# Split norms of a two-layer cross-attention kernel: high part and whole value both scaled from PSUM, with new orders on every engine

**Trace summary.** The page is one execution under the profiler, slowest core; times in us unless marked ns, Lnnn a source line. Parts: engine busy times, 40 slices in busy tenths (PEclk is TensorE's granted clock), DMA queues, the critical chain, the costliest instruction groups (busy, mean ns, idle before and its releaser), DMA issues.

```text
span 141.9 us, 3422 instructions; the slowest of 8 cores (140.6 to 141.9 us)
## 1 busy us (share of the span) xinstructions
PE 132.2 (93%) x1220; PEld 109.2 (77%) x1220; DVE 109.7 (77%) x252; ACT 91.7 (65%) x175; POOL 66.0 (47%) x119
## 2 busy tenths in 40 slices
...
GB/s 109 168 310 314 254 256 348 326 333 256 23 0 2 5 0 0 5 0 0 0 5 0 0 2 5 0 0 0 5 0 0 7 0 5 0 0 5 0 2 74
DMA packets 2768, 9.99 MB, mean 70 GB/s; under 512 B 448, under 2 KB 768, under 8 KB 2112
## 3 DMA queue, kind: packets, MB, share of 16 engines
...
q10 hardware_dynamic: 80, 0.05, 0.1%
...
## 4 chain that ended last, share of the span: by engine, by line
PE 63%; DVE 13%; DMA 13%; SPq 4%; issue 3%; ACT 1%; POOL 0%; ACTq 0%; DVEq 0%
PE banks L1178 16%; DMA raw<-in_w_dram 13%; PE banks L1489 8%; PE banks L1192 7%; PE banks L1506 5%; PE banks L1409 5%; PE banks L1299 4%; PE banks L1518 3%; PE banks L1275 2%; PE banks L1241 2%; PE banks L1344 2%; SPq L1048 2%; DVE negmax_of L1852 2%; DVE ext L1992 2%; PE banks L1312 1%
## 5 line engine op out<-in xcount | busy, mean ns | idle before, releaser
L1192 PE MATMUL banks<-filler 128*128 128x128 f32 x122 | 20.5, 306 | 1.0 <-DVE filler L1707 1.0
L1852 DVE TENSOR_REDUCE negmax_of<-banks 128x4 f32<-128x1024 f32 x16 | 19.2, 1217 | 0.4
L1192 PEld LDWEIGHTS banks<-filler 128*128 128x128 f32 x122 | 17.3, 211 | 2.8 <-DVE filler L1707 1.0
L1105 POOL TENSOR_TENSOR xs<-xs,rows 128x256 f32<-128x256 f32 x16 | 11.4, 732 | 17.2 <-DVE lo_b L1814 8.5
L1076 POOL TENSOR_TENSOR rstd<-meanvar,half 128x2 f32<-128x2 f32 (+1 forms) x10 | 6.6, 656 | 22.7 <-DVE meanvar L1789 22.7
L1676 ACT ACTIVATE probs<-banks 128x1024 f32<-128x1024 f32 x16 | 15.2, 1031 | 1.4 <-PE banks L1344 1.4
L1990 DVE TENSOR_REDUCE ext<-raw 128x1 f32<-128x1024 f32 (+2 forms) x10 | 12.1, 1207 | 1.3 <-DMA raw<-in_w_dram 1.3
L1992 DVE TENSOR_REDUCE ext<-raw 128x1 f32<-128x1024 f32 (+2 forms) x10 | 11.9, 1204 | 0.0
L1119 POOL TENSOR_TENSOR hid_lo<-hid,hid_hi 128x256 fp32r<-128x256 f32 x16 | 11.4, 738 | 1.0 <-ACT hid_hi L1694 1.0
L1689 ACT ACTIVATE hid<-banks,vec 128x256 f32<-128x256 f32 x16 | 7.2, 472 | 6.9 <-PE banks L1178 6.9
L1113 POOL TENSOR_TENSOR w_lo<-w,w_hi 128x512 fp32r<-128x512 f32 x8 | 10.0, 1285 | 3.4 <-ACT w_hi L1543 3.4
...
## 6 DMA issues: line engine op xcount, KB each, us to landing
...
```

What stands on the lines that cost most here:

```text
L1105: nc.gpsimd.tensor_tensor(xs[:, T * b + t, :], xs[:, T * b + t, :], rows[:, r, :], ALU.add).then_inc(S(f"biased{b}"), 1)
L1192: nc.tensor.matmul(o[:, 0:WARM_N], filler[:], filler[:], start=True, stop=True)
L1852: nc.vector.tensor_reduce(negmax_of[:, g, t, 4 * qd:4 * qd + 4].rearrange("p (h par) -> p par h", par=2), o.rearrange("p par (h k) -> p pa ...
```

**Old kernel.**

| | us |
|---|---|
| runs of the kernel before | 143.59 median (143.07 to 146.49, 3 runs) |
| the profiled execution | 143.66 |
| its slowest core, core 1, first to last instruction | 141.9 |
| the other seven cores | 140.6 to 141.5 |

**Task.**

```
# layer 0
x = x + (attn(LN1(x) @ Wq, LN2(y) @ Wkv) @ Wproj + bproj)            # norms a1, a2
x = x + gelu(LN3(x) @ W1 + b1) @ W2 + b2                             # norm a3
# layer 1, linear(x, w) = x @ fake_quant(w).T
x = x + linear(self_attn(LN(x)), o1)                                 # norm b1
x = x + linear(cross_attn(LN(x), ctx), o2)                           # norm b2
h, gate = split(linear(LN(x), ff1));  x = x + linear(h * gelu(gate), ff2)   # norm b3
# LN(x) = (x - mean) * rsqrt(var + 1e-5) * g + b
```

**Modification.** Three parts. (1) `lt` and `lh` of the norms a3, b1 and b3 are replaced by `hi` and `whole`: two instructions with the same scale and bias, both from PSUM, one writing the rounded tile, the other the whole one, neither waiting for the other. The engines are the same as before (tables HIGH_BY and WHOLE_BY). The PSUM pair is now freed by `ll`, and the users of the low part wait for that; `mhi` waits for the two `hi` of each half. (2) All four lists are new. (3) The planner's arrival times of the first loads are other numbers; no DMA is moved.

```diff
-BY_ACT = ["lt:b1", "out2:xa"]
+BY_ACT = ["out2:xa"]
+
+HIGH_BY = {"a3": (ACT_, DVE_), "b1": (ACT_, ACT_), "b3": (ACT_, DVE_)}
+WHOLE_BY = {"a3": (ACT_, DVE_), "b1": (ACT_, ACT_), "b3": (ACT_, DVE_)}
...
-                elif name == "lh":
-                    n = rest[0]
-                    drained(act, (f"lt:{n}:{rest[1]}", b))
+                elif name in ("hi", "whole"):
+                    n, f = rest[0], int(rest[2])
                     c_, w = columns(n, rest[1])
-                    f_ = slice(0, F if f"lt:{n}" in BY_ACT else 1)
-                    nc.scalar.copy(hi_t[n, b][:, f_, c_], full_t[n, b][:, f_, c_]).then_inc(S(f"hi_{n}{b}_{ACT_}"), 1)
...
+                    o = filled(act, (f"lt:{n}:{rest[1]}", b))
+                    to = (hi_t if name == "hi" else full_t)[n, b]
+                    nc.scalar.activation(to[:, f, c_], o[:, f, 0:w], ACT.Identity, bias=col(f"{n}_b", f),
+                                         scale=col(f"{n}_g", f)).then_inc(S(f"{name}_{n}{b}_{f}_{rest[1]}"), 1)
...
+                    nc.vector.tensor_scalar(to[:, f, c_], o[:, f, 0:w], col(f"{n}_g", f), col(f"{n}_b", f), ALU.mult,
+                                            ALU.add).then_inc(S(f"{name}_{n}{b}_{f}_{rest[1]}"), 1)
...
-                    dve.wait_ge(S(f"hi_{n}{b}_{half_of(f'lt:{n}', f)}"), int(rest[1]) + 1)
+                    dve.wait_ge(S(f"hi_{n}{b}_{f}_{rest[1]}"), 1)
+                    dve.wait_ge(S(f"whole_{n}{b}_{f}_{rest[1]}"), 1)
                     nc.vector.tensor_tensor(lo_t[n, b][:, f, c_], full_t[n, b][:, f, c_], hi_t[n, b][:, f, c_].bitcast(F32),
-                                            ALU.subtract).then_inc(S(f"lo_t_{n}{b}"), 1)
+                                            ALU.subtract).then_inc(release((f"lt:{n}:{rest[1]}", b)), 1)
```

The lists, cut to the stretches that the prediction speaks of. DVE, the opening; behind a3; behind b1; the end:

```diff
-        set:section set:sel ctxz ln:a1:0 ctxa ln:a1:1 lz:a1:0 set:mask lt:a1:0 ln:a1:0' ln:a1:1' ck:xa q:xa:0 lz:a1:0'
+        set:sel set:mask ln:a1:0 ctxz ln:a1:1 ctxa lz:a1:0 lt:a1:0 set:section ln:a1:0' ln:a1:1' ck:xa q:xa:0 lz:a1:0'
...
-        stats:2:0 out3:xa:0 ln:a3:0 out3:xa:1 ln:a3:1 out1:xa:1' out1:xa:0' lz:a3:0 stats:3:0 lt:a3:0 lh:a3:0
+        stats:2:0 out3:xa:0 ln:a3:0 out3:xa:1 ln:a3:1 out1:xa:0' out1:xa:1' lz:a3:0 hi:a3:0:1 whole:a3:0:1 ll:a3:0:1
...
-        acc0:0' acc0:1' ln:b1:0' q:sa:0 k:sa:0 ln:b1:1' k:sa:1 stats:5:0 lz:b1:0' max:sa:0:0:1 max:sa:0:0:0 q:sa:1
-        max:sa:0:1:0 ll:b1:0:1' ll:b1:0:0' max:sa:0:1:1 max:sa:0:2:0 k:sa:0' max:sa:0:2:1 max:sa:0:3:0 max:sa:0:3:1
+        ll:b1:0:1 acc0:0' acc0:1' ln:b1:0' ln:b1:1' q:sa:0 k:sa:0 k:sa:1 stats:9:0 lz:b1:0' max:sa:0:0:0 max:sa:0:0:1
+        q:sa:1 ll:b1:0:0' ll:b1:0:1' max:sa:0:1:0 max:sa:0:1:1 max:sa:0:2:0 max:sa:0:2:1 k:sa:0' max:sa:0:3:0
```

ACT around b1, the exponentials and b3:

```diff
-        hhi:6' mlp0:7' mlp0:4' hhi:4' hhi:7' lt:b1:0 level:0 ctx:xb lh:b1:0 level:1 q:sa:0 k:sa:0 k:sa:1 stk:q:0
+        hhi:4' mlp0:7' mlp0:6' hhi:6' mlp0:5' hhi:7' hhi:5' level:0 whole:b1:0:0 hi:b1:0:1 hi:b1:0:0 whole:b1:0:1
+        level:1 level:2 q:sa:0 k:sa:0 k:sa:1 stk:q:0 stk:k:0 stk:k:1 stk:q:1 q:sa:1 hi:b1:0:1' hi:b1:0:0'
...
-        level:19 table:tanh lt:b3:0 lt:b3:1 lh:b3:0 lh:b3:1 mlp1:0 mlp1:2 mlp1:3 hid:0 mlp1:1 hid:2 hid:3 mlp1:4 hid:1
+        exp:xb:1:1 val:xb:0:1 val:xb:1:1 out2:xb:0 level:16 out2:xb:1 level:17 level:18 table:tanh level:19 hi:b3:0:0
+        hi:b3:1:0 whole:b3:0:0 whole:b3:1:0 mlp1:0 mlp1:3 hid:0 mlp1:1 hid:3 mlp1:5 mlp1:2 mlp1:4 hid:5 hid:1 hid:2
```

PE through the self attention, and behind b3:

```diff
-        exp:sa:1:1 val:sa:0:2 neg:sa:2 exp:sa:1:2 max:sa:1:3:1 exp:sa:1:3 val:sa:0:3 spread:1 exp:sa:2:0 exp:sa:2:1
-        exp:sa:2:2 neg:sa:3 exp:sa:2:3 val:sa:1:0 val:sa:1:1 val:sa:1:2 val:sa:1:3 exp:sa:3:0 exp:sa:3:1 exp:sa:3:2
-        exp:sa:3:3 val:sa:2:0 val:sa:2:1 val:sa:2:2 val:sa:2:3 val:sa:3:0 val:sa:3:1 val:sa:3:2 val:sa:3:3 ck:xb
+        exp:sa:2:1 exp:sa:2:2 neg:sa:3 val:sa:1:0 val:sa:1:1 val:sa:1:2 exp:sa:2:3 exp:sa:3:0 exp:sa:3:1 val:sa:1:3
+        val:sa:2:0 val:sa:2:1 exp:sa:3:2 exp:sa:3:3 val:sa:2:2 val:sa:2:3 val:sa:3:0 val:sa:3:1 val:sa:3:2 val:sa:3:3
+        out3a:sa:0 out3a:sa:1 out3:sa:0 ck:xb out3:sa:1 cv:xb lt:b2:0 q:xb:0 lt:b2:1 max:xb:1:0 max:xb:0:0 kq:xb:0:0
...
-        out3:xb:1 lt:b3:0 lt:b3:1 mhi:0 mhi:2 mlp1:0 mhi:3 mlp1:2 mhi:1 mlp1:3 mlp1:1 mhi:5 mhi:4 mlp1:4 mhi:7 mlp1:5
+        out3:xb:1 lt:b3:0 lt:b3:1 mhi:0 mhi:5 mhi:1 mhi:3 mlp1:0 mlp1:3 mhi:2 mlp1:1 mlp1:2 mlp1:5 mhi:4 mlp1:4 mhi:6
+        down1:0:1 mhi:7 mlp1:7 mlp1:6 down1:0:0 down1:1:1 down1:1:0 down1:2:0 down1:2:1 down1:3:0 down1:3:1 down1:4:1
```

POOL before the norm b1 (ten `hlo` ahead of `scal:0:1` instead of nine, three instead of four between it and `scal:0:3`):

```diff
-        ln:a3:0' hlo:3 hlo:0 hlo:1 lb:a3:0' hlo:4 hlo:2 hlo:6 hlo:7 hlo:5 hlo:0' scal:0:1 hlo:2' hlo:3' hlo:5' hlo:1'
-        ln:b1:0 scal:0:3 hlo:4' hlo:6' hlo:7' int:0 int:1 ln:b1:0' lb:b1:0' int:2 int:3 int:4 int:5 set:vx set:neg
...
+        ln:a3:0' hlo:0 hlo:7 hlo:2 lb:a3:0' hlo:4 hlo:3 hlo:6 hlo:5 hlo:3' hlo:0' scal:0:1 hlo:2' hlo:1' hlo:4'
+        ln:b1:0 scal:0:3 hlo:5' hlo:6' hlo:7' int:0 int:1 int:2 ln:b1:0' set:vx int:3 lb:b1:0 set:neg int:4 int:5
```

More of the change, by code:

```diff
@@ L591 @@
-        out3a:sa:0 out3:sa:0 out3a:sa:1 out3:sa:1 cv:xb lt:b2:0 q:xb:0 lt:b2:1 max:xb:1:0 max:xb:0:0 q:xb:1 neg:xb:0
-        kq:xb:0:0 kq:xb:1:0 max:xb:1:1 max:xb:0:1 exp:xb:1:0 exp:xb:0:0 kq:xb:1:1 neg:xb:1 val:xb:1:0 val:xb:0:0
-        exp:xb:1:1 kq:xb:0:1 exp:xb:0:1 out1:xb:0 val:xb:1:1 val:xb:0:1 out2:xb:0 out1:xb:1 out3:xb:0 out2:xb:1
-        out3:xb:1 lt:b3:0 lt:b3:1 mhi:0 mhi:2 mlp1:0 mhi:3 mlp1:2 mhi:1 mlp1:3 mlp1:1 mhi:5 mhi:4 mlp1:4 mhi:7 mlp1:5
-        mhi:6 mlp1:6 mlp1:7 down1:0:1 down1:0:0 down1:1:1 down1:1:0 down1:2:0 down1:2:1 down1:3:1 down1:3:0 down1:4:0
@@ L596 @@
-        down1:4:1 down1:5:0 down1:6:0 down1:7:0 down1:5:1 down1:6:1 down1:7:1
+        ctx:xa lt:a1:0 ck:xa q:xa:0 cv:xa max:xa:0:1 max:xa:1:0 lt:a1:0' max:xa:0:0 max:xa:1:1 q:xa:0' neg:xa:0
+        kq:xa:0:1:0 max:xa:1:1' max:xa:0:0' max:xa:0:1' exp:xa:0:1:0 max:xa:1:0' kq:xa:1:1:0 exp:xa:1:1:0 kq:xa:0:0:0
+        exp:xa:0:0:0 kq:xa:1:0:0 exp:xa:1:0:0 neg:xa:0' val:xa:0:0 val:xa:1:0 kq:xa:0:0:0' exp:xa:0:0:0' out1:xa:1
+        out1:xa:0 kq:xa:1:0:0' exp:xa:1:0:0' kq:xa:0:1:0' exp:xa:0:1:0' kq:xa:1:1:0' exp:xa:1:1:0' out2:xa:0
@@ new lines @@
+        val:xa:0:0' val:xa:1:0' out3:xa:0 out3:xa:1 out1:xa:0' out1:xa:1' ctx:xb out2:xa:0' lt:a3:0 out3:xa:0'
+        out3:xa:1' mlp0:1 mlp0:7 mlp0:2 mlp0:0 mlp0:6 mlp0:5 mlp0:3 lt:a3:0' down0:0 mlp0:4 down0:1 down0:2 mlp0:3'
+        mlp0:2' mlp0:0' ext:0 mlp0:1' spread:0 down0:3 down0:4 down0:5 down0:6 mlp0:4' down0:7 mlp0:6' mlp0:7'
+        down0:0' down0:1' mlp0:5' down0:2' down0:3' lt:b1:0 down0:4' down0:5' down0:6' down0:7' q:sa:0 k:sa:0 k:sa:1
+        stk:q:0 stk:q:1 stk:k:0 stk:k:1 q:sa:1 max:sa:0:0:0 lt:b1:0' max:sa:0:0:1 max:sa:0:1:0 stk:q:2 stk:k:2 stk:q:3
@@ L597 @@
+        down1:0:1 mhi:7 mlp1:7 mlp1:6 down1:0:0 down1:1:1 down1:1:0 down1:2:0 down1:2:1 down1:3:0 down1:3:1 down1:4:1
+        down1:4:0 down1:5:0 down1:5:1 down1:6:0 down1:7:0 down1:6:1 down1:7:1
     """,
     ACT_: """
-        table:start ctx:xa lt:a1:0 q:xa:0 cv:xa lt:a1:0' whi:3 whi:0 whi:1 q:xa:0' neg:xa:0 whi:4 whi:2 exp:xa:0:1:0
-        whi:6 exp:xa:1:0:0 whi:7 exp:xa:0:0:0 exp:xa:1:1:0 neg:xa:0' val:xa:0:0 val:xa:1:0 exp:xa:0:0:0' whi:5
-        exp:xa:0:1:0' exp:xa:1:0:0' out2:xa:0 exp:xa:1:1:0' val:xa:0:0' val:xa:1:0' out2:xa:0' lt:a3:0 lh:a3:0
@@ L602 @@
-        table:gelu mlp0:0 mlp0:3 hhi:0 hhi:3 mlp0:1 hhi:1 mlp0:2 lt:a3:0' lh:a3:0' mlp0:4 mlp0:5 hhi:4 hhi:5 hhi:2
-        mlp0:7 mlp0:6 hhi:6 mlp0:3' hhi:7 mlp0:0' hhi:0' mlp0:5' mlp0:2' hhi:3' hhi:5' hhi:2' mlp0:1' hhi:1' mlp0:6'
-        hhi:6' mlp0:7' mlp0:4' hhi:4' hhi:7' lt:b1:0 level:0 ctx:xb lh:b1:0 level:1 q:sa:0 k:sa:0 k:sa:1 stk:q:0
-        stk:k:0 stk:q:1 level:2 stk:k:1 q:sa:1 lt:b1:0' lh:b1:0' stk:q:2 stk:k:2 level:3 stk:q:3 k:sa:0' level:4
-        stk:k:3 level:5 stk:k:0' stk:k:1' level:6 k:sa:1' table:exp v:sa v:sa' stk:k:3' stk:k:2' level:7 exp:sa:0:0
```

126 lines of the change are left out of this document (69 added, 57 removed).

**Predicted.** Bound by a relay of load, DVE, PE, DVE, ACT, chain, PE. Terms 0, +0.1, 0, +0.45, -0.9, 0, -0.7 sum to -1.05, or -1.15 with +0.1 absorbed: 143.66 to 142.5; 8-in-10 range 140.8 to 144.6.

**After the run.** Faster: a run takes 1.5% less time than it did.

| | before | after |
|---|---|---|
| the runs | 143.07, 143.59, 146.47, 146.49 us (median 145.03) | 141.01, 141.08, 141.32, 154.49 us (median 141.20) |
| ratio | | 0.985, 95% interval 0.981 to 0.989 |
| the profiled execution | 143.66 | 141.32 |
| its slowest core, span | core 1, 141.9 | core 3, 139.5 |
| the other seven cores | 140.6 to 141.5 | 138.4 to 139.2 |

The change is 1.5% faster, less than the 2% that separates faster from no change; 142.5 was forecast. The ratio compares undisturbed runs alone, that is the two lowest of the kernel before (143.07 and 143.59) and the three lowest of the changed one.

What follows compares the result with a forecast made beforehand.

Steps and rivals of the forecast that it cites:

- The opening, 0: Up to the first `mlp0` at 37.84: an earlier first norm is swallowed by waits for loads; 0, bounds -0.4 to +0.4.
- a sign of being wrong: At the opening's end: a first `mlp0` away from 37.8 by more than 0.5 us would show the prediction wrong.
- the opening passes: Rival, in the opening: the first norm's start holds the slow cores, up to 1.0 comes through, 141.5; chance 0.12.
- The clock, no term: Whole kernel: all windows stand at granted clock 1.00 and nothing empties PE, so the clock adds nothing.
- The first MLP, +0.1: First `mlp0` to 62.5: PE's work is the same and the window can only grow where PE waits; +0.1.
- Norm b1, first group, 0: At norm b1: four ACT scalings delay `k:sa:0` by 0.4, but DVE feels nothing; 0, bounds -0.2 to +1.3.
- Norm b1, second group, +0.45: In the DVE-limited stage: DVE stands before `ll` for ACT's four scalings; +0.45, bounds 0 to +0.75.
- End of the self attention, -0.9: Behind the last exponential: six `val` remain instead of eight, two moved into PE's idle time; -0.9, from 0 to -1.6.
- Chain to b3, 0: From 104.7 to 127.1: the same chain of dependent work; 0, within 0.4 on either side.
- `mhi`, -0.4: At norm b3: the two `hi` come first and end at 126.62, so `mhi` starts at 126.73; -0.4.
- The last MLP, -0.3: From `mhi` on: PE's products take 11.6 us against 12.0, with one `down1` drawn forward; 0.3 more counted as gain.
- the direct writes gain nothing: Rival, at norm b3: something other than the roundings holds `mhi`, only the tail counts, 143.5; chance 0.08.

Runs made afterwards that it cites:

- experiment 2: The kernel before with only DVE's opening list as in the changed kernel: 143.65 us, ratio 1.000 to the kernel before.
- experiment 1: The changed kernel with DVE's opening list put back as it was before: 142.02 us, ratio 0.988 to the kernel before.
- experiment 4: The kernel before with `out3:xa:0` moved behind `val:xa:1:0'` in PE's list, as in the changed kernel: 143.81 us, ratio 1.001.
- experiment 3: The changed kernel with `out3:xa:0` moved back ahead of `val:xa:1:0'` in PE's list: 142.43 us, ratio 0.991 to the kernel before.
- experiment 8: The changed kernel with `val:sa:2:0` and `val:sa:2:1` put back behind the last `exp` in PE's list: 142.85 us, ratio 0.992 to the kernel before.
- experiments 8 to 12: The changed kernel with, in turn, two `val` back (0.992), last MLP's old lists (0.988), a maximum's product earlier (0.995), b3 roots earlier (0.988), both latter moves (0.995).
- experiment 7: The changed kernel with the old norm (scaling, then rounding from SBUF) in the new one's places: 142.59 us, ratio 0.988 to the kernel before.
- experiment 9: The changed kernel with the last MLP's lists on PE, ACT and DVE as before: 142.79 us, ratio 0.988 to the kernel before.
- experiment 5: The kernel before with the new norm alone, in the places of scaling and rounding: 146.82 us, ratio 1.017.
- experiments 5 and 6: The kernel before with the new norm alone (146.82 us, ratio 1.017), and with the new norm plus DVE's new opening list (144.22 us, ratio 1.001).

**Why the prediction came out as it did.**

The time, 141.3 in the profiled execution and 141.2 in the median, lies within the range and 1.2 to 1.3 below the forecast. The gain is twice the forecast one: behind the first `mlp0` it is 1.54 where 1.15 was added up, and the rest came from the opening, which stood at 0. That the time is in the range is owed to the width of the range, not to the opening's reasoning. Step by step:

**The opening, 0: this step failed.** It measured -0.81 on the slowest core, beyond the 0.5 that the prediction had named as a sign of being wrong. The part on DVE's early start was right: the loads swallow it, in the old lists (experiment 2) and on the waiting cores of the new ones (experiment 1). The step that failed is the one on PE's order. I had seen it and given the wrong sign: "with `out3:xa:0` now behind both `val:xa'` on PE, DVE has to wait for it" stood as a loss of up to 0.4. That is what it costs in the old lists (0.37, experiment 4); in the new ones undoing it cost 0.80 (experiment 3): without this step the new lists would have lost 0.55 there, 13.23 against 12.68.

What I missed is that there are two gates. One is the load: on cores whose last sweep waits for it, the first `mlp0` comes 12.68 behind the sweep before and 12.43 after. Of the 0.81 on the slowest core this is 0.25 (0.23 by its own rows); the other 0.58 is that its sweep could start at 24.59 and not at 25.17. Loads landed at other times in each execution (a last waiting sweep at 24.95 in experiment 3, 25.96 in experiment 8, with no DMA moved), so these 0.58 belong to the two profiled executions, not surely to the change. The other gate is the chain over PE, ACT and DVE, which shows on cores whose sweeps don't wait: `mlp0` at 37.3 before (core 6 alone), 36.0 after (cores 0, 1 and 4), of which the early start can be 0.5 (experiment 1). How much of this reaches the time can only be bounded: the medians of the first `mlp0` are 37.3 before, 36.2 in the changed kernel and 36.4 to 36.8 in the experiments 8 to 12.

The rival "the opening passes" gave 141.5, nearest to the time, but its mechanism, the early start, isn't what the runs show. That the sweep moved from between `lz:a3:0` and `lt:a3:0` buys nothing was not tested by itself; the traces agree, as from that normalization to the first `mlp0` it is 3.53 before and 3.44 after.

**The clock, no term:** right for the two profiled executions. But the kernel before loses its full clock in the opening of many other executions (last section).

**The first MLP, +0.1:** +0.03. POOL's last scale step ends at 58.24, with `mlp0` 0.81 earlier; 59.0 was counted for a `mlp0` at 37.84.

**Norm b1, first group, 0:** +0.23. ACT's four scalings took 58.27 to 61.01 with `level:0` as worked out, `ll` ended at 61.77 (forecast 62.5 less 0.81), although its two halves took 1.18 beside POOL's conversion, where they take 0.75 in the second group:

```profile
60.59 1.18 DVE L1839 TENSOR_TENSOR lo_b<-full_b,hi_b 128x256 fp32r<-128x256 f32 x2
```

But `q:sa:0` started at 62.12 and `k:sa:0` at 62.83, 0.3 and 0.4 later than forecast, and the first maximum with them: "DVE feels nothing" was wrong by 0.2.

**Norm b1, second group, +0.45:** +0.05. The stall before `ll` isn't there. Taken at a first `mlp0` of 37.84, the scalings run from 68.5 to 70.4, 0.3 earlier than I counted, and DVE reaches `ll` at 70.5, half a microsecond later: both halves are done. A stall of the same size, 0.45, stands one maximum later, before the fourth, and PE is its releaser. From the first maximum to `neg:sa:0` that makes 13.97 (core 1) instead of 13.55 (before, core 7). It is won back right behind: PE starts the first exponential's scores 2.81 after `neg:sa:0` instead of 3.21, with four fillers ahead of them where there were six. So the sum of this step missed by 0.4, from a place that I hadn't looked at. The four scalings take 2.0 us, as the rows had it. The Trainium skill's table in "VectorE: DVE Perf Modes" (section on the TRN2 errata) has 172 cycles and one for each element from PSUM, which gives an estimate of 0.36 for 256 columns. Measured, with scale and bias, is 0.56, so the estimate of 142.1 by that page had the stall's absence right by a price that the rows don't bear out.

**End of the self attention, -0.9:** -1.22. The two `val` are worth 0.80 (experiment 8; 0.91 forecast, but 48 matmuls take 2.86 where 64 take 3.66), and 0.4 came from a last `exp` that is earlier, by the trace since DVE frees a bank earlier.

**Chain to b3, 0, and `mhi`, -0.4:** together -0.44, of which -0.30 is the direct write (experiment 7).

**The last MLP, -0.3:** -0.20 in all. Its order is worth 0.39 to a kernel with the new norm (experiment 9); half of that only pays back the 0.19 that the late `ll` costs (experiment 5).

The rival "the direct writes gain nothing" was given 0.08. In the old orders they even lose, 0.6 (experiments 5 and 6); in the new ones they gain 0.3 (experiment 7).
